# Causal attention: VectorE's maximum writes the masked scores of all rows to SBUF, the exponentials are taken there in place, keys stand in blocks of 32, and the engines' orders are rewritten

## The chip, the cores and the metric

The kernel runs on one core of one Trainium2 chip. The metric is device time in microseconds (us) of one launch. TensorE is PE in the profile (its weight loads are PEld), VectorE DVE, ScalarE ACT, GpSimd POOL, and SP issues the DMAs.

## The reference

Two layers over x of 4 batches, 1024 positions, 128 features. Layer 0 adds a causal softmax attention (16 heads of 64) and a gated feed-forward branch to x; layer 1 adds a linear attention and a mixture of experts. The change lies in layer 0's attention:

```python
q, k, v = jnp.split(qkv, [D, 2 * D], axis=-1)        # B, S, H, D = 4, 1024, 16, 64
logits = jnp.einsum('bqhd,bkhd->bhqk', q, k) / jnp.sqrt(D)
logits = jnp.where(jnp.tril(ones), logits, -0.7 * finfo.max)
probs = jax.nn.softmax(logits, axis=-1)
attn = jnp.einsum('bhqk,bkhd->bqhd', probs, v)
out = jnp.einsum('bqhd,hde->bqe', attn, out_w) + out_b
```

## The kernel before

The attention runs over 32 units; a unit is one batch and one pair of heads. In a unit the 1024 queries are eight rows of 128; row r needs 128 (r + 1) keys. For every row and both heads:

- PE places the scores in PSUM (`place_scores`): rows 7, 6, 5, 4 in the two-bank tile `both`, rows 0 with 1, 2 and 3 in `flips_all`. For rows 0 to 3 it then adds the causal mask by four small matmuls (L1062); for rows 4 to 7 DVE does it.
- DVE takes the negated row maximum (`maximum`): for rows 4 to 7 by one custom instruction per head (L712), which also writes the masked scores back to PSUM; for rows 0 to 3 by one TENSOR_REDUCE for both heads (L715). A small instruction that reads the accumulator follows each L712.
- ACT takes the exponentials from PSUM into `big` in SBUF, in an order of 32-key blocks (`softmax`, L549), with the row sum.
- DVE inverts the sums (`invert`, L726), POOL multiplies (`scale`, L468), DVE transposes 32x32 blocks in `big` (`turn`, L734).
- SP moves the blocks of one group of rows between partitions, from `big` to `across`, by 16 DMAs (`move`, L365). Group 0 is rows 0, 1, 6, 7 (semaphore `moved0`), group 1 rows 2 to 5 (`moved1`). A move starts when the last transpose of its group is done.
- PE multiplies the moved probabilities with the values (`weigh`, L1123) and projects (`join`, L1149). PE's unit u scores unit u and weighs unit u - 1; projections of unit u + 1 (L1021, L1034) stand between.

`big` and `across` hold one unit each. So nothing may be written to a group's part of `big` before the move of that group of the unit ahead has landed. In the kernel before, ACT's exponential is the first writer and waits for `moved`. Rows 7, 1, 0, 6 come first in a unit, then 2, 5, 3, 4; row 6 is the last of group 0 to be transposed, row 4 of group 1.

All orders are written out by hand in each engine's `unit`; every engine works in order. `BANK` says which PSUM bank a projection uses; the `Tally` lists count semaphores in the order of the code. At the end of a batch, POOL also computes five small instructions of the next layer's norm (`second_deviation`, L453 to L459, in units 10, 18 and 26), and DVE some statistics.

Of the kernel before, what the change touches and what calls it, by code (L numbers as in the profile page):

```python
# [92 lines left out]
BANK = {('v', 1): 1, ('qk', 1, 1): 2, ('qk', 0, 1): 0, ('qk', 0, 0): 1, ('qk', 1, 0): 2, ('v', 0): 2, ('o', 0): 0, ('o', 1): 1}  # L93
# [31 lines left out]
EARLY = (('qk', 1, 1), ('qk', 0, 0))  # L125
# [48 lines left out]
def layer0(block, sem, sbuf, kept, early, shared, b2_sb, x, qkv_w, qkv_b, out_w, out_b, w_gate, w_up, w_down, ln_w, ln_b, w_slow, w_out, Wg, b1, late):  # L174
# [15 lines left out]
                ((7, 0), -1), ((7, 1), -1), ((1,), -1), ((0,), -1), ((6, 1), -1), ((6, 0), -1), ((2,), -1), ((5, 0), -1), ((5,  # L190
                1), -1), ((3,), -1), ((4, 0), -1), ((4, 1), -1),
            ])
    exps_at = Tally([
                ((7, 0), 0), ((7, 1), 0), ((6, 1), 0), ((6, 0), 0), ((5, 0), 0), ((5, 1), 0), ((4, 0), 0), ((4, 1), 0),
            ])
    uses_at = [Tally([
                (('s', 4), 0), (('qk', 0, 1), 1), (('s', 6), 0), (('s', 5), 0), (('o', 0), -1),
            ], head=(), tail=(('o', 0),)),
               Tally([
                (('v', 1), 1), (('s', 4), 0), (('qk', 0, 0), 1), (('s', 6), 0), (('s', 5), 0), (('o', 1), -1),  # L200
            ], head=(), tail=(('o', 1),)),
               Tally([
                (('qk', 1, 1), 1), (('qk', 1, 0), 1), (('v', 0), 1),
# [5 lines left out]
                ((7, 0), 0), ((7, 1), 0), ((0, 1), 0), ((1, 0), 0), ((1, 1), 0), ((0, 0), 0), ((6, 0), 0), ((6, 1), 0), ((2,  # L209
                0), 0), ((2, 1), 0), ((5, 0), 0), ((5, 1), 0), ((3, 1), 0), ((3, 0), 0), ((4, 1), 0), ((4, 0), 0),  # L210
            ])
    recips_at = Tally([
                ((0,), -1), ((4,), -1), ((1,), -1), ((6,), -1), ((2,), -1), ((5,), -1), ((3,), -1),
# [7 lines left out]
    with ctx:  # L221
# [7 lines left out]
        ident_half = sb("ident_half", [P, 2, P], BF16)  # L229
        mask_half = sb("mask_half", [P, P], BF16)  # L230
        mask = sb("mask", [P, ROWS * P], BF16)
# [3 lines left out]
        spare = sb("spare", [P, 496])  # L235
# [22 lines left out]
        ident_made, const_step, halves_made, mask_made = sem("ident_made"), sem("const_step"), sem("halves_made"), sem("mask_made")  # L258
# [27 lines left out]
        def probs_of(row, h):  # L286

            return rows_at(row).rearrange("p b (j q) -> p b j q", q=64)[:, :, :, 32 * h:32 * (h + 1)]
# [5 lines left out]
        def scores_of(row, h):  # L294

            lo, hi = place_of(row)
            return (pair if step_of(row) < SMALL else flips)[h][:, lo:hi]

        def both_scores(row):

            lo, hi = place_of(row)
            return (both if step_of(row) < SMALL else flips_all)[:, :, lo:hi]

        def maximum_of(row, h):

            return (h,) if row in (4, 5, 6, 7) else ()
# [6 lines left out]
        def exponents_of(u, step, h):  # L313

            if step >= SMALL:
                return bank_kept[h], uses_at[h](u, "s", step)
            return probs_ready, exps_at(u, STEP_ROWS[step][0], h)
# [66 lines left out]
        def _(pool):  # L384
# [6 lines left out]
            pool.memset(mask_half[:], 0.0).then_inc(const_step, 1)  # L391
            pool.memset(ident_half[:], 0.0).then_inc(const_step, 1)
            pool.wait_ge(const_step, 4)
            for h in range(2):
                part = slice(D * h, D * (h + 1))
                if h:
                    pool.wait_ge(halves_made, 3)
                pool.affine_select(out=mask_half[part, :], in_=mask_half[part, :], compare_op=ALU.is_ge, fill=MASKED, base=0,
# [82 lines left out]

            def unit(u):
                scale(u, 7, 0)
                scale(u, 7, 1)
                scale(u, 0, 1)
                scale(u, 1, 0)
                scale(u, 1, 1)
# [2835 lines left out]
```

## Time and profile before

| | us |
|---|---|
| median of 3 runs (lowest, highest) | 1450.26 (1446.13, 1450.79) |
| the profiled execution | 1448.5 |
| its span, first to last instruction | 1446.7 |
| PE busy in the span | 1399.0 |
| DVE busy | 1253.5 |
| ACT busy | 930.7 |
| POOL busy | 970.6 |

The profiled execution is 1.8 us longer than its span and 1.8 us under the median. Busy time is a sum over stages of different kinds: the 32 units of attention fill the stretch from about 68 to 900 us, layer 1 the rest. The granted clock of TensorE is 0.995 of full speed over the span, so its 2.4 GHz level.

### The profile page before, as it was taken

The numbers are of one execution on the slowest core, as the hardware profiler recorded it, in microseconds if no ns is written. First come the engines' busy times: TensorE is split into PE (matmuls) and PEld (weight loads), VectorE is DVE, ScalarE is ACT, GpSimd is POOL, SyncE is SP. The second block draws the span as 40 slices with busy tenths as digits, with TensorE's granted clock in tenths as the row PEclk, the third lists the DMA queues.
The fourth block names the chain that finished last, engine by engine and source line by source line (L and its number), as shares of the span: only waits on it lengthen the run. The fifth ranks groups of instructions, "written<-read, shape, count | busy, mean of one in ns | idle before, by whom it ended". The sixth has DMA issues, their size and how long they took to land.

```text
span 1446.7 us, 28735 instructions
## 1 busy us (share of the span) xinstructions
PE 1399.0 (97%) x9794; PEld 854.0 (59%) x9794; DVE 1253.5 (87%) x2222; ACT 930.7 (64%) x1862; POOL 970.6 (67%) x758
## 2 busy tenths in 40 slices
PE   8989999999999999999999998999999999999998
PEld 6645555555555555555555554556767676776767
DVE  7578788888888888878888887689999999999997
ACT  3367677666776767767677775557665575657552
POOL 5145555556555556555646554659999999999895
PEclk9999999999999999999999998999999999999999
DMA  8057877867778688787877877400000000000000
GB/s 194 1 124 193 196 174 183 198 165 188 187 181 196 163 191 191 173 194 168 193 189 169 193 169 195 97 0 1 1 8 8 1 8 1 8 9 1 8 1 15
DMA packets 77147, 164.08 MB, mean 113 GB/s; under 512 B 31410, under 2 KB 43724, under 8 KB 77004
## 3 DMA queue, kind: packets, MB, share of 16 engines
q1 hardware_dynamic: 77004, 162.24, 47.1%
q8 instruction: 81, 1.33, 0.4%
q14 instruction: 62, 0.51, 0.1%
HBM read 9.08 MB, written 2.10 MB: 8 GB/s over the span
## 4 chain that ended last, share of the span: by engine, by line
PE 78%; DVE 9%; issue 6%; POOL 6%; ACT 1%; DVEq 0%; POOLq 0%; ACTq 0%
PE accum L1123 15%; PE both L1057 11%; PE both L2817 9%; PE flips_all L1057 5%; PE flips_all L2840 4%; PE flips_all L1149 4%; PE misc L1021 4%; PE flips_all L2829 3%; PE flips_all L1021 3%; PE flips_all L2877 2%; POOL big L468 2%; PE flips_all L1034 2%; PE accum L2829 2%; PE misc L1034 2%; PE accum L2840 2%
## 5 line engine op out<-in xcount | busy, mean ns | idle before, releaser
L468 POOL TENSOR_SCALAR big<-big,recip 128x384 f32<-128x384 f32 (+7 forms) x512 | 375.1, 748 | 401.4 <-DVE recip L726 401.0
L734 DVE STREAM_TRANSPOSE big<-big 128x896 f32<-128x896 f32 (+7 forms) x288 | 346.0, 1223 | 20.8 <-POOL big L468 20.4
L1123 PE MATMUL accum<-across,v_sb 128*64 128x256 f32 (+1 forms) x2560 | 283.3, 364 | 13.7 <-issue 13.4
L549 ACT ACTIVATE big<-both,neg_max 128x1024 f32<-128x1024 f32 (+3 forms) x256 | 243.1, 952 | 54.9 <-DVE neg_max L712 37.8
L712 DVE CUSTOM_DVE_ANT_0 both<-both,mask 128x1024 f32<-128x1024 f32 (+3 forms) x256 | 255.2, 1038 | 22.1 <-PE both L1057 19.5
L1123 PEld LDWEIGHTS accum<-across,v_sb 128*64 128x64 f32 x2560 | 178.8, 138 | 157.8 <-issue 92.9
L1057 PE MATMUL both<-qk_sb 64*128 64x512 f32 (+3 forms) x1024 | 212.9, 533 | 13.0 <-ACT big L549 11.2
L549 ACT ACTIVATE big<-flips_all,neg_max 128x256 f32<-128x256 f32 (+3 forms) x256 | 132.2, 525 | 101.2 <-DVE neg_max L715 80.8
L1625 POOL TENSOR_TENSOR prod<-xnT,qs 128x1024 f32<-128x1024 f32 (+3 forms) x32 | 180.2, 5638 | 8.3 <-DVE qs L2330 8.3
L2817 PE MATMUL both<-slow_sb,h_T 128*128 128x512 f32 x384 | 179.6, 594 | 0.0
L715 DVE TENSOR_REDUCE neg_max<-flips_all 128x2 f32<-128x512 f32 (+3 forms) x128 | 102.1, 818 | 87.7 <-PE flips_all L1062 86.7
L1057 PEld LDWEIGHTS both<-qk_sb 64*128 64x128 f32 x1024 | 92.0, 187 | 90.8 <-issue 90.8
L1617 POOL TENSOR_TENSOR prod<-xnT 128x1024 f32<-128x1024 f32 (+2 forms) x24 | 109.0, 4543 | 8.0 <-DVE xnT L2330 8.0
L2817 PEld LDWEIGHTS both<-slow_sb,h_T 128*128 128x128 f32 x384 | 69.6, 191 | 72.0 <-issue 67.7
L1057 PE MATMUL flips_all<-qk_sb 64*128 64x384 f32 (+3 forms) x512 | 101.2, 482 | 1.2 <-ACT qk_sb L528 0.9
L1663 POOL TENSOR_TENSOR terms<-terms 128x1024 f32<-128x1024 f32 x42 | 99.3, 2365 | 2.6 <-DVE terms L2418 0.7
L2840 PEld LDWEIGHTS flips_all<-w_qk,hid 128*128 128x128 f32 x736 | 87.9, 193 | 16.2 <-issue 10.5
L2840 PE MATMUL flips_all<-w_qk,hid 128*128 128x128 f32 x736 | 91.4, 278 | 2.6 <-ACT hid L1824 2.1
L2370 DVE TENSOR_REDUCE misc<-prod 128x16 f32<-128x1024 f32 (+3 forms) x32 | 90.1, 2817 | 1.4 <-POOL prod L1625 1.4
L1824 ACT ACTIVATE hid<-flips_all,columns 128x512 f32<-128x512 f32 x81 | 55.1, 684 | 54.5 <-PE flips_all L2829 46.6
L1878 ACT ACTIVATE e_buf<-both 128x1024 f32<-128x1024 f32 x64 | 65.4, 1021 | 35.3 <-PE both L2817 35.0
L480 POOL TENSOR_TENSOR x<-o_buf,x 128x512 f32<-128x512 f32 x64 | 80.2, 1274 | 8.7 <-ACT o_buf L575 8.7
(231 smaller groups left out, 2395.1 us busy)
## 6 DMA issues: line engine op xcount, KB each, us to landing
across<-big SPq DMA_DIRECT2D x1024, 144.0 KB, 2.5
out<-x SPq DMA_DIRECT2D x8, 256.0 KB, 2.3
x<-in_L_attn_x SPq DMA_DIRECT2D x3, 512.0 KB, 5.7
slow_sb<-in_L_attn_w_slow SPq DMA_DIRECT2D x3, 512.0 KB, 7.5
w_qk<-in_L_attn_qkv_w SPq DMA_DIRECT2D x2, 512.0 KB, 6.2
xn<-in_L_ffn_W SPq DMA_DIRECT2D x1, 1024.0 KB
x<-in_L_attn_x SPq DMA_DIRECT2D x2, 256.0 KB, 3.2
qs<-in_L_attn_qkv_w SPq DMA_DIRECT2D x1, 512.0 KB, 6.6
```

Of the source, the lines that this page charges most:

```text
L468: pool.tensor_scalar(part, part, recip[:, u % 2, SLOTS.index(row), h:h + 1], 0.0, ALU.mult, ALU.add).then_inc(scaled, 1)
L549: last = act.activation(probs_of(row, h).rearrange("p b j k -> p j b k"), scores_of(row, h).rearrange("p (j b k) -> p j b k", b=MOVES, k=3 ...
L712: last = dve.tensor_tensor_reduce(out=src, in0=src, in1=mask[:, P * (ROWS - 1 - row):], scale=-1.0, scalar=-MASKED, op0=ALU.add, op1=ALU.m ...
L715: last = dve.tensor_reduce(out=dst, in_=both_scores(row), axis=AX.X, op=ALU.max, negate=True)
L734: dve.transpose(part, part).then_inc(turned[group_of(row)], 1)
L1021: last = pe.matmul(pool_of[k][D * h:D * (h + 1), :], lhsT=w_qk[:, c, at:at + D], rhs=xnT[:, u // PAIRS, 512 * half:512 * (half + 1)], star ...
L1057: last[h] = pe.matmul(scores_of(row, h)[:, a - lo:z - lo], lhsT=q[part, P * row:P * (row + 1)], rhs=k[part, a - lo:z - lo], start=True, st ...
L1123: last = pe.matmul(dst, lhsT=values_of(u, j, h), rhs=keys_of(g, rows[n:n + 2], j, h), start=j == 0, stop=j == rows[n + 1])
L1617: pool.tensor_tensor(prod[s % 2][:, 0:s, :], ks[:, 0:s, :], ks[:, s:s + 1, :].broadcast_to([P, s, HD]), ALU.mult).then_inc(prod_ready, 1)
L1625: pool.tensor_tensor(prod[s % 2][:, s:2 * s + 1, :], ks[:, 0:s + 1, :], qs[:, s % 2:s % 2 + 1, :].broadcast_to([P, s + 1, HD]), ALU.mult). ...
L2817: last = pe.matmul(places[k][:, 512 * half:512 * (half + 1)], lhsT=h_T[:, P * s:P * (s + 1)], rhs=slow_sb[:, c, 512 * half:512 * (half + 1 ...
L2840: last = pe.matmul(places[k][:, P * s:P * (s + 1)], lhsT=hid[:, e % 2, j, P * s:P * (s + 1)], rhs=w2_sb[:, e, j, :], start=j == 0, stop=j ...
```

## The change

DVE's custom instruction now takes the maximum of all eight rows, one per head, and writes the masked, negated scores to the row's place in `big`. It therefore is the first writer of `big`, and waits for `moved` in place of ACT. ACT's exponential works in place in `big`. A PSUM bank is free after DVE's instruction, not after ACT's. To have the blocks of 32 keys in place already, PE reads the keys in an order of 32-blocks, so a row's scores leave PE in that order, in two halves of equal size for rows 4 to 7 (448 and 448 columns for row 6, before 512 and 384). The mask's matmuls for rows 0 to 3, their constants and POOL's instructions that made them are gone. The layout of `big` and `across` within a row is head by head.

```diff
             def maximum(u, row, *h):
-                dst = neg_max[:, u % 2, row, :]
-                if h:
-                    src = scores_of(row, *h)
-                    last = dve.tensor_tensor_reduce(out=src, in0=src, in1=mask[:, P * (ROWS - 1 - row):], scale=-1.0, scalar=-MASKED,
-                                                    op0=ALU.add, op1=ALU.min, accum_out=dst[:, h[0]:h[0] + 1])
-                else:
-                    last = dve.tensor_reduce(out=dst, in_=both_scores(row), axis=AX.X, op=ALU.max, negate=True)
-                last.then_inc(max_ready, 1)
+                if u:
+                    dve.wait_ge(moved[group_of(row)], 16 * MOVES * MOVES * u)
+                n = 32 * (row + 1)
+                for k in h or range(2):
+                    last = dve.tensor_tensor_reduce(out=probs_of(row, k).rearrange("p (c d) n -> p c d n", c=2), in0=scores_of(row, k),
+                                                    in1=mask[:, :, 32 * ROWS - n:].rearrange("p (c d) n -> p c d n", c=2),
+                                                    scale=-1.0, scalar=-MASKED, op0=ALU.add, op1=ALU.min,
+                                                    accum_out=neg_max[:, u % 2, row, k:k + 1])
...
             def softmax(u, row, h):
-                if u:
-                    act.wait_ge(moved[group_of(row)], 16 * MOVES * MOVES * u)
-                last = act.activation(probs_of(row, h).rearrange("p b j k -> p j b k"),
-                                      scores_of(row, h).rearrange("p (j b k) -> p j b k", b=MOVES, k=32), ACT.Exp, scale=-1.0 if maximum_of(row, h) else 1.0,
+                part = probs_of(row, h)
+                act.activation(part, part, ACT.Exp, scale=-1.0, bias=neg_max[:, u % 2, row, h:h + 1],
...
             def place_scores(u, row):
+                keys = k[:, 0:P * (row + 1)].rearrange("p (j b k) -> p b j k", b=MOVES, k=32)
+                halves = ((0, 2), (2, 4)) if step_of(row) < SMALL else ((0, 4),)
...
-                for half in range(2 * (step_of(row) >= SMALL)):
-                    for h in range(2):
-                        part = slice(D * h, D * (h + 1))
-                        last[h] = pe.matmul(scores_of(row, h)[:, P * row + D * half:P * (row + 1)], lhsT=ident_half[part, half, :],
-                                            rhs=mask_half[part, 0:P - D * half], start=False, stop=half == 1)
...
             def score(u, step):
-                        pe.wait_ge(*exponents_of(owner, before, h))
+                        pe.wait_ge(max_ready, maxima_at(owner, STEP_ROWS[before][0], h))
```

The orders change on every engine. On DVE, between the maxima of row 6 and the last transpose of group 0, before (`x2` is two instructions in sequence; a row with only `neg_max` reads an accumulator):

```order
L726 RECIPROCAL recip<-row_sum 128x2
L712 ISA both,neg_max<-both,mask 128x896
L712 ISA neg_max 128x1
L712 ISA both,neg_max<-both,mask 128x896
L712 ISA neg_max 128x1
L726 RECIPROCAL recip<-row_sum 128x4
L734 STREAM_TRANSPOSE big<-big 128x4x512
L734 STREAM_TRANSPOSE big<-big 128x4x64
L726 RECIPROCAL recip<-row_sum 128x2
L734 STREAM_TRANSPOSE big<-big 128x4x128
L715 TENSOR_REDUCE neg_max<-flips_all 128x2
L734 STREAM_TRANSPOSE big<-big 128x4x7x32 x2
```

And of the change, the same place of the program, from row 6's maxima on:

```order
L689 ISA big,neg_max<-both,mask 128x4x224
L689 ISA neg_max 128x1
L689 ISA big,neg_max<-both,mask 128x4x224
L689 ISA neg_max 128x1
L706 RECIPROCAL recip<-row_sum 128x4
L714 STREAM_TRANSPOSE big<-big 128x4x512
L706 RECIPROCAL recip<-row_sum 128x2
L714 STREAM_TRANSPOSE big<-big 128x4x64
L714 STREAM_TRANSPOSE big<-big 128x4x128
L714 STREAM_TRANSPOSE big<-big 128x4x224 x2
L689 ISA big,neg_max<-flips_all,mask 128x4x96
```

Row 2's maximum (before the one TENSOR_REDUCE between row 1's transpose and row 6's two) now stands behind row 6's transposes, and the inversion of row 6 (RECIPROCAL 128x2) one transpose earlier.

On POOL, where a batch has ended (unit 10), before; 7x32 is row 6, 3x32 row 2:

```order
L468 TENSOR_SCALAR big<-big,recip 128x4x7x32 x2
L453 TENSOR_TENSOR rstd<-var,eps 128x8
L454 TENSOR_SCALAR rstd<-var 128x8
L455 TENSOR_SCALAR neg<-var 128x8
L457 TENSOR_TENSOR rstd<-rstd,minus_half 128x2x8
L459 TENSOR_TENSOR shift<-rstd,neg 128x2x8
L468 TENSOR_SCALAR big<-big,recip 128x4x3x32 x2
```

And of the change; 224 is row 6, 192 row 5:

```order
L447 TENSOR_SCALAR big<-big,recip 128x4x224
L432 TENSOR_TENSOR rstd<-var,eps 128x8
L433 TENSOR_SCALAR rstd<-var 128x8
L434 TENSOR_SCALAR neg<-var 128x8
L436 TENSOR_TENSOR rstd<-rstd,minus_half 128x2x8
L438 TENSOR_TENSOR shift<-rstd,neg 128x2x8
L447 TENSOR_SCALAR big<-big,recip 128x4x224
```

The five norm instructions stood behind both of row 6's multiplications, and now stand between them.

On PE, from the first `weigh` of a unit (it waits for `moved0`) to row 6's scores, before:

```order
L1123 MATMUL accum<-across,v_sb 64x4x64 x4
L1057 MATMUL flips_all<-qk_sb 128x128 x2
L1062 MATMUL flips_all<-mask_half,ident_half 128x128 x2
L1062 MATMUL flips_all<-mask_half,ident_half 128x64 x2
L1057 MATMUL flips_all<-qk_sb 128x256 x2
L1062 MATMUL flips_all<-mask_half,ident_half 128x128 x2
L1062 MATMUL flips_all<-mask_half,ident_half 128x64 x2
L1057 MATMUL both<-qk_sb 128x512 x2
L1057 MATMUL both<-qk_sb 128x384 x2
```

And of the change:

```order
L1098 MATMUL accum<-across,v_sb 64x4x64 x4
L1038 MATMUL flips_all<-qk_sb 128x128 x2
L1038 MATMUL flips_all<-qk_sb 128x256 x2
L1038 MATMUL both<-qk_sb 128x448 x4
L1001 MATMUL misc<-xnT,w_qk 64x512 x2
```

The mask's eight matmuls are gone, and two projections that stood before the first `weigh` now follow row 6.

## Rows read from the trace of the kernel before

**Rows 1.** Windows, 400 to 600 us: length, busy us of each engine, clock, DMA share.
```profile
core 0: us, PE busy (x) PEld busy (x) DVE busy (x) ACT busy (x) POOL busy (x), PEclk, DMA share, GB/s
400.00:600.00 200.00, 196.57 (x1616) 107.53 (x1612) 170.59 (x295) 140.40 (x325) 113.58 (x143) 1.00 0.78 186
```

**Rows 2.** Timeline of DVE: row 7's first maximum in the first and last unit.
```profile
68.47 1.23 DVE L712 CUSTOM_DVE_ANT_0 both<-both,mask 128x1024 f32<-128x1024 f32 x1 [2.40 <-PE both L1057]
...
877.90 1.20 DVE L712 CUSTOM_DVE_ANT_0 both<-both,mask 128x1024 f32<-128x1024 f32 x1
```

**Rows 3.** One line, L365, 425 to 436 us: one move of group 0.
```profile
L365 SPq DMA_DIRECT2D across<-big x16: 507/591/833, 425.0 to 434.7; - x16
...
DMA to landing us min/median/max: 2.4/2.6/3.0
```

**Rows 4.** Timeline of ACT, the first exponential after it: start us, us, what.
```profile
437.37 1.11 ACT L549 ACTIVATE big<-both,neg_max 128x1024 f32<-128x1024 f32 x1
```

**Rows 5.** Timeline of DVE in that unit, from row 7's maximum to row 6's transposes.
```profile
435.94 1.20 DVE L712 CUSTOM_DVE_ANT_0 both<-both,mask 128x1024 f32<-128x1024 f32 x1
437.06 0.14 DVE L712 DVE_READ_ACCUMULATOR2_ANT neg_max<- 128x1 f32 x1
...
440.40 1.02 DVE L715 TENSOR_REDUCE neg_max<-flips_all 128x2 f32<-128x512 f32 x2 [2.02 <-PE flips_all L1062]
...
441.90 1.10 DVE L712 CUSTOM_DVE_ANT_0 both<-both,mask 128x896 f32<-128x896 f32 x1 [0.41 <-PE both L1057]
...
444.26 2.64 DVE L734 STREAM_TRANSPOSE big<-big 128x2048 f32<-128x2048 f32 x2
446.82 0.12 DVE L726 RECIPROCAL recip<-row_sum 128x2 f32<-128x2 f32 x1
446.87 0.69 DVE L734 STREAM_TRANSPOSE big<-big 128x512 f32<-128x512 f32 x1
447.48 0.92 DVE L715 TENSOR_REDUCE neg_max<-flips_all 128x2 f32<-128x768 f32 x1
448.32 2.08 DVE L734 STREAM_TRANSPOSE big<-big 128x896 f32<-128x896 f32 x2
```

**Rows 6.** The chain of work in order of time, 437 to 442 us: start, us, what.
```profile
437.65 1.51 PE accum L1123 x16
439.16 0.42 PE flips_all L1057 x4
439.58 0.09 PE flips_all L1062 x4
439.67 0.51 PE flips_all L1057 x4
440.18 0.09 PE flips_all L1062 x4
440.27 1.58 PE both L1057 x8
```

**Rows 7.** Timeline of POOL, row 6's two multiplications of that unit.
```profile
447.04 2.00 POOL L468 TENSOR_SCALAR big<-big,recip 128x896 f32<-128x896 f32 x2 [1.18 <-DVE recip L726]
```

**Rows 8.** Groups by line and shape, 300 to 700 us: count, busy us, mean ns.
```profile
L712 DVE CUSTOM_DVE_ANT_0 both<-both,mask 128x640 f32<-128x640 f32 x32 | 25.7, 844 | 1.6 <-PE both L1057 0.4
...
L549 ACT ACTIVATE big<-flips_all,neg_max 128x256 f32<-128x256 f32 x30 | 14.0, 470 | 17.1 <-DVE neg_max L715 17.1
```

**Rows 9.** Groups by line, whole span: in layer 1, an exponential in SBUF, a Relu from PSUM.
```profile
L1880 ACT ACTIVATE e_buf<-e_buf 128x1024 f32<-128x1024 f32 x64 | 67.7, 1057 | 2.0
L1878 ACT ACTIVATE e_buf<-both 128x1024 f32<-128x1024 f32 x64 | 65.4, 1021 | 35.3 <-PE both L2817 35.0 <-DVE xnT L2330 0.3
```

**Rows 10.** Timeline of POOL in unit 10: first norm instruction, next multiplication.
```profile
345.97 0.20 POOL L453 TENSOR_TENSOR rstd<-var,eps 128x8 f32<-128x8 f32 x1
...
350.06 0.59 POOL L468 TENSOR_SCALAR big<-big,recip 128x384 f32<-128x384 f32 x1
```

**Rows 11.** One move of group 1 (line L365, 410.66 to 424 us), and ACT behind it.
```profile
L365 SPq DMA_DIRECT2D across<-big x16: 507/592/1456, 410.7 to 421.2; - x16
...
423.71 0.58 ACT L549 ACTIVATE big<-flips_all,neg_max 128x384 f32<-128x384 f32 x1 [1.95 <-DMA across<-big]
```

More of the change, by code:

```diff
@@ L294, in scores_of @@
         def scores_of(row, h):
+            n = 32 * (row + 1)
+            if step_of(row) < SMALL:
+                return pair[h].rearrange("p (c w) -> p c w", c=2)[:, :, 0:2 * n].rearrange("p c (d n) -> p c d n", d=2)
             lo, hi = place_of(row)
[L297 to L306, printed above, removed]
+            return flips[h][:, lo:hi].rearrange("p (c d n) -> p c d n", c=2, d=2)
         def use_of(u, *key):
@@ L313, in exponents_of @@
         def exponents_of(u, step, h):
-            if step >= SMALL:
-                return bank_kept[h], uses_at[h](u, "s", step)
-            return probs_ready, exps_at(u, STEP_ROWS[step][0], h)
+            return probs_ready, max(exps_at(u, row, h) for row in STEP_ROWS[step])
         def done(u):
@@ L1050, in place_scores @@
                 q, k = qk_sb[:, u % 2, 0, :], qk_sb[:, u % 2, 1, :]
[L1051 removed]
                 last = [None, None]
[L1053 to L1054 removed]
+                keys = k[:, 0:P * (row + 1)].rearrange("p (j b k) -> p b j k", b=MOVES, k=32)
+                halves = ((0, 2), (2, 4)) if step_of(row) < SMALL else ((0, 4),)
+                for a, z in halves:
                     for h in range(2):
[L1056 to L1063 removed]
+                        part, dst = slice(D * h, D * (h + 1)), scores_of(row, h)
+                        dst = dst[:, a // 2, :, :] if step_of(row) < SMALL else dst
+                        last[h] = pe.matmul(dst, lhsT=q[part, P * row:P * (row + 1)], rhs=keys[part, a:z, :, :], start=True, stop=True)
                 return last
@@ L1129, in keys_of @@
             def keys_of(g, rows, j, h):
[L1131 removed]
+                lo, n = start_of(rows[0]), 32 * (rows[0] + 1)
                 if j <= rows[0]:
[L1133 to L1134 removed]
+                    at, w = lo + n * h + 32 * j, 2 * n + 32 * h
+                    first = min(at, PIECES - 2 * w)
+                    two = across[g][:, :, first:first + 2 * w].rearrange("p a (i w) -> p a i w", i=2)
+                    return two[:, :, :, at - first:at - first + 32]
+                at = lo + 2 * n + (n + 32) * h + 32 * j
                 return across[g][:, :, at:at + 32].unsqueeze(2)
```

165 lines of the change are left out of this document (72 added, 93 removed).

## The prediction

> **What bounds the kernel now.** I began with the busy time of a stretch of attention. There PE is busy for 196.57 of 200 us, DVE for 170.59, and the DMA engines for 78% [rows 1]. A PE at 98% looks like the bound. The Trainium skill (Trainium Kernel Development and Optimization, Performance Expectations) says that matmul busy time is a bad measure, because matmuls are pipelined, and that weight loads are a better one; they fill 107.53 of the 200 us. So I looked for the wait that ends last in a unit.
>
> A unit lasts 26.11 us in the mean: row 7's first maximum starts at 68.47 us in the first unit and at 877.90 us in the last, 31 units later [rows 2]. In one unit the 16 DMAs of group 0 start at 425.0, and the last is issued at 434.7 and lands 2.6 us on, at 437.3 [rows 3]. ACT's exponential of row 7 starts at 437.37 [rows 4], though its maximum was ready at about 437.2 [rows 5]: it waits for the landing. PE turns to the same moved data at 437.65 [rows 6]. From there the path runs through PE (weigh, small rows, row 6) to 441.85, DVE's maxima of row 6 from 441.90, the transposes of rows 7, 0, 1, row 2's maximum, and row 6's transposes, which end at 448.32 + 2.08 = 450.40 [rows 5]. Then the next move starts. So a ring of 12.3 us of move and 13.1 us of work behind it makes 25.4 us; a move of 13.0 us, as group 1 shows (410.7 to 423.71 [rows 11]), makes 26.1, the mean. The ring is the bound, with PE close to it.
>
> **The change, part by part.** All is counted from the landing of group 0. The wait for it goes from ACT to DVE. What is queued behind DVE's wait is every maximum, inversion and transpose. Before, DVE had from row 6's last transpose (450.40, or 425.0 one unit earlier) to row 7's maximum at 435.94, that is 10.9 us of work. Row 2's maxima now come on top (0.84, from 447.48 to 448.32 [rows 5]) and row 3's two are dearer by some 0.15 than one reduction, so 11.9 us. That lies under the move's 12.3 to 13.0, and DVE can start row 7 when the data lands.
>
> *Row 6's scores.* PE ends them at 441.85, 4.55 us after the landing. Two sets of mask matmuls, 0.09 each, leave this path [rows 6]: 4.37. Keys in blocks of 32 cost nothing by the nearest rows: weigh already reads such blocks, 896 columns in 1.51 us, against 1.58 for the 896 contiguous columns of row 6 [rows 6]. The equal halves have the same columns.
>
> *Small maxima.* Rows 1 and 0 were two reductions, and are now four custom instructions that must end before row 6's. The shortest custom in the trace takes 0.844 us for 640 elements [rows 8], and 1.20 for 1024 [rows 5]; about 1.0 ns an element gives 0.46 for 256 and 0.33 for 128. One starts 1.12 after the other though it lasts 1.20, so 0.09 of each is hidden [rows 5]: 2 x (0.37 + 0.24) = 1.21. Nothing hidden, and 0.14 for each read of the accumulator, gives 2 x (0.46 + 0.33 + 0.28) = 2.13. They start where the reductions did, 440.40, 3.10 after the landing, less 0.18. By the first price they end at 4.13, with row 7's inversion at 4.25, under row 6's scores; I take it, since it is what this very instruction does in the larger rows. By the second they end at 5.05 (5.17 with the inversion) and cost 0.75.
>
> *Row 6's maxima and the small rows' inversion*: 441.90 to 444.26, 2.36, so from 4.42 (0.05 after PE) to 6.78. The destination is SBUF instead of PSUM; no row shows this instruction so, and I take it as equal.
>
> *Transposes.* Rows 7 and 0 fill 444.26 to 446.82. Row 1 with 512 elements fills 0.61, and row 6's two of 896 fill 2.08, so row 0 with 256 is about 0.34 and row 7 is 2.22 [rows 5]. Row 7 ends at 9.00, and row 6's inversion follows at once. ACT must have row 6's exponentials by then. Its first exponential of row 7 can start at 1.4, and the two take 1.15 each, to 3.7. The four small ones start at 4.3, and at 0.47 for 256 elements [rows 8] and some 0.37 for 128 take 1.7; one eviction of 0.7 follows, then row 6's two at about 1.04: 8.8. For the source in SBUF an exponential of 1024 takes 1.057 us, a Relu from PSUM 1.021 [rows 9], so I added 0.036 to each and some 0.14 in all for the four; this makes 8.9. It fits by a tenth. Should it not, each 0.1 late costs 3 us in all.
>
> *A new wait.* POOL starts 0.22 after the inversion (446.82 to 447.04) and takes 1.00 for each head of row 6 [rows 5, 7]. Before, row 1's transpose and row 2's maximum stood between and hid this. Now rows 0 and 1 do, 0.34 + 0.61 = 0.95, against 0.22 + 1.00 + 0.05: row 6's first transpose starts at 10.27, not 10.0. Two transposes, 2.08, end at 12.35.
>
> So 13.10 becomes 12.35: 0.75 us a unit, times 31 units, is 23.3 us. If the POOL wait were nothing, it is 1.02 a unit, 31.6. With the dear small maxima it is zero.
>
> *The norm on POOL.* In units 10, 18 and 26 five small instructions run from 345.97 to 350.06, 4.09 us [rows 10]. Before, both of row 6's multiplications were ahead of them, and what waited was row 2, off the ring. Now the second head of row 6 stands behind them, its transpose with it, and so the whole ring: 3 x 4.09 = 12.3 us on the path.
>
> *Group 1.* Its data must land before row 2's maximum, or DVE stops. The move starts after row 4's transpose, and lands 13.0 us later at the most that these rows show [rows 11]. DVE comes to row 2 0.4 to 1.1 us of waiting and 12.35 us of work after that transpose: 12.8 to 13.5. A wait of 0.2 is taken up by DVE's slack ahead of row 7. I cost it at nothing.
>
> *Off the ring.* A bank is free one exponential earlier, and PE drops four sets of mask matmuls, 0.36 us; both move PE further under the ring. Removing POOL's constants ahead of the first unit, and the new bank table, I cost at nothing: the first unit's DVE waits for PE, not POOL [rows 2]. Layer 1 is not touched.
>
> **The sum.** 1448.5 (the profiled execution; its span of 1446.7 and 1.8 around it) - 23.3 + 12.3 = 1437.5. The median of before is 1.8 higher, which I leave in the range: 1438.
>
> **The rivals.**
>
> *Slower: the four small maxima.* If nothing of one hides under the next, they take 2.13, row 6's maxima start 0.75 later, and the gain of a unit is gone while the norm's 12.3 stay: 1461. It decides from about 1.9 us on for the four, where a unit gains 0.2 and the time passes 1454.6. For it speaks a rule of the Trainium skill (VectorE: DVE Perf Modes, The DRAIN you can't avoid): the next Vector instruction does not start until the pipe of the one before is empty. By that rule the sum would be 1461. The trace does not agree for long instructions: the accumulator is read at 437.06, while the maximum lasts from 435.94 for 1.20, to 437.14 [rows 5]. No row shows short ones.
>
> *A larger gain.* The norm's instructions don't hold the ring, because a unit that starts late catches up, or because POOL's wait is hidden: 1448.5 - 23.3 = 1425; with the wait hidden too, 1417. Against it: nothing in a ring can catch up, unless moves get shorter than 12.3.
>
> *No change.* ACT comes late with row 6. It has a tenth to spare; 0.4 late makes 0.35 a unit, 10.9 us, which the norm eats up: 1450. For it speaks the thin margin, and that DVE waits longer for row 7's data than ACT did, so all of ACT's work is behind it; against it that ACT's evictions of projections stand behind row 6 now, all but one.
>
> *PE is the bound after all.* Then the four sets of masks alone, 4 x 0.09 = 0.36 a unit, give 11.5 over 32 units: 1437. It is the same time for another reason, and the trace would tell: no wait of DVE for a DMA.
>
> **How the numbers follow.** Forecast, with PE's case, 1431 to 1445: 0.52. Larger gain, 1415 to 1431: 0.18. No change: 0.14. Slower: 0.16. Runs of before spread from 1446.13 to 1450.79, and 0.3% (4.4 us) is about what can be told from no change here; the forecast and the larger gain are faster by that, 0.70. The range of 8 in 10 is 1420 to 1456: it leaves out the best of the larger gains and the worst of the slower case. The forecast alone is 1431 to 1445.
>
> **What would show it.** In the profile after: DVE's first maximum of row 7 waits for the DMA, 0.4 to 1.1 us in most units, and ACT no longer does; mean unit 25.75 us (26.11 - 0.75 + 12.3 / 31); 12.35 us from landing to the end of row 6's transposes; a wait of DVE for POOL of about 0.3 us ahead of row 6's transpose, and of 4 us in units 10, 18 and 26; small maxima under 0.40 us apart; an exponential of 1024 elements at 1.06 to 1.15 us. I am wrong if group 1's landing stops DVE for longer than 0.5 us, if PE's scores wait for DVE, or if the custom instruction costs more with SBUF as destination.

## The result, and the profile after

The changed kernel takes 1434.84 us (median of 7 runs, 1429.64 to 1439.25); the kernel before, run beside it on the same chip, 1449.93 (7 runs, 1443.62 to 1450.79). The ratio is 0.9909, with a 95% interval of 0.9891 to 0.9927. The profiled execution takes 1435.5 us, its span is 1433.8.

The windows of the stretch of [rows 1], after the change:

```profile
400.00:600.00 200.00, 191.74 (x1496) 105.93 (x1494) 174.09 (x387) 142.74 (x326) 116.17 (x149) 0.98 0.78 185
```

PE is busy 4.8 us less than in [rows 1], DVE 3.5 more, and the mean granted clock is 0.98, not 1.00. A loss of clock was not in the forecast.

DVE's timeline of one unit, from row 7's maximum to row 2's, answers to [rows 5] (start, us, what; in brackets the idle time before it and what ended that):

```profile
433.23 1.23 DVE L689 CUSTOM_DVE_ANT_0 big<-both,mask 128x1024 f32<-128x1024 f32 x1 [1.90 <-DMA across<-big]
434.38 0.08 DVE L689 DVE_READ_ACCUMULATOR2_ANT neg_max<- 128x1 f32 x1
434.38 1.22 DVE L689 CUSTOM_DVE_ANT_0 big<-both,mask 128x1024 f32<-128x1024 f32 x1
...
435.58 0.42 DVE L689 CUSTOM_DVE_ANT_1 big<-flips_all,mask 128x256 f32<-128x256 f32 x1
...
435.93 0.42 DVE L689 CUSTOM_DVE_ANT_1 big<-flips_all,mask 128x256 f32<-128x256 f32 x1
...
436.28 0.29 DVE L689 CUSTOM_DVE_ANT_1 big<-flips_all,mask 128x128 f32<-128x128 f32 x1
...
436.49 0.29 DVE L689 CUSTOM_DVE_ANT_1 big<-flips_all,mask 128x128 f32<-128x128 f32 x1
436.70 0.08 DVE L689 DVE_READ_ACCUMULATOR2_ANT neg_max<- 128x1 f32 x1
436.92 0.17 DVE L706 RECIPROCAL recip<-row_sum 128x2 f32<-128x2 f32 x1
437.67 1.09 DVE L689 CUSTOM_DVE_ANT_1 big<-both,mask 128x896 f32<-128x896 f32 x1 [0.59 <-PE both L1038]
...
439.79 2.28 DVE L714 STREAM_TRANSPOSE big<-big 128x2048 f32<-128x2048 f32 x1
442.00 0.12 DVE L706 RECIPROCAL recip<-row_sum 128x2 f32<-128x2 f32 x1
442.04 1.01 DVE L714 STREAM_TRANSPOSE big<-big 128x256 f32<-128x256 f32 x2
443.26 2.10 DVE L714 STREAM_TRANSPOSE big<-big 128x896 f32<-128x896 f32 x2 [0.21 <-POOL big L447]
445.41 0.56 DVE L689 CUSTOM_DVE_ANT_1 big<-flips_all,mask 128x384 f32<-128x384 f32 x1
```

DVE now stands where ACT stood and waits for the landing. Its four small maxima (256, 256, 128, 128 elements) follow each other by 0.35 and 0.21 us, without a gap. Row 6 waits 0.59 for PE, and the first transpose of row 6 waits 0.21 for POOL. The transposes end at 443.26 + 2.10 = 445.36.

ACT in the same unit: the exponentials from SBUF, and row 6's, which come in good time for the transposes.

```profile
434.50 1.15 ACT L529 ACTIVATE big<-big,neg_max 128x1024 f32<-128x1024 f32 x1 [3.33 <-DVE neg_max L689]
...
437.33 0.39 ACT L529 ACTIVATE big<-big,neg_max 128x128 f32<-128x128 f32 x1
...
440.31 1.03 ACT L529 ACTIVATE big<-big,neg_max 128x896 f32<-128x896 f32 x1
```

Row 7's first maximum in the first and the last unit, which answers to [rows 2]:

```profile
69.74 1.23 DVE L689 CUSTOM_DVE_ANT_0 big<-both,mask 128x1024 f32<-128x1024 f32 x1 [2.40 <-PE both L1038]
...
872.01 1.23 DVE L689 CUSTOM_DVE_ANT_0 big<-both,mask 128x1024 f32<-128x1024 f32 x1 [1.54 <-DMA across<-big]
```

The 31 units between take 802.27 us, before 809.43: 7.2 less. Ahead of them 1.3 us are lost (in the runs below, kernels that begin like the changed one reach this point at 67.9 to 69.7 us, so this is within their scatter); behind the last of them stand 1433.8 - 872.0 = 561.8 us, before 568.8: 7.0 less. So only about half of the gain lies in the ring that the forecast spoke of.

### The profile page after: what moved, and what is told of

Same layout as the page of the kernel before. It is cut to its first block and busy times, and to the rows that moved or that the text cites. A ratio compares the mean times of both kernels' runs of the same rounds, so it can differ in the third digit from the quotient of the medians.

```text
span 1433.8 us, 27832 instructions
## 1 busy us (share of the span) xinstructions
PE 1372.5 (96%) x9282; PEld 843.2 (59%) x9282; DVE 1264.4 (88%) x2606; ACT 933.8 (65%) x1862; POOL 967.2 (67%) x750
## 3 DMA queue, kind: packets, MB, share of 16 engines
q8 instruction: 77, 1.26, 0.4%
## 5 line engine op out<-in xcount | busy, mean ns | idle before, releaser
L447 POOL TENSOR_SCALAR big<-big,recip 128x768 f32<-128x768 f32 (+7 forms) x512 | 372.7, 746 | 350.1 <-DVE recip L706 349.6
L529 ACT ACTIVATE big<-big,neg_max 128x256 f32<-128x256 f32 (+7 forms) x512 | 391.2, 765 | 169.7 <-DVE neg_max L689 169.5
L1098 PE MATMUL accum<-across,v_sb 128*64 128x256 f32 (+1 forms) x2560 | 281.0, 367 | 16.2 <-issue 15.6
L689 DVE CUSTOM_DVE_ANT_1 big<-both,mask 128x896 f32<-128x896 f32 (+2 forms) x192 | 175.6, 952 | 20.2 <-PE both L1038 20.0
L1038 PEld LDWEIGHTS both<-qk_sb 64*128 64x128 f32 x1024 | 98.5, 190 | 106.7 <-issue 87.4
L689 DVE CUSTOM_DVE_ANT_1 big<-flips_all,mask 128x256 f32<-128x256 f32 (+3 forms) x256 | 112.3, 485 | 25.1 <-PE flips_all L1038 21.7
L1038 PE MATMUL flips_all<-qk_sb 64*128 64x384 f32 (+3 forms) x512 | 96.9, 476 | 10.4 <-DVE neg_max L689 8.8
L689 DVE CUSTOM_DVE_ANT_0 big<-both,mask 128x1024 f32<-128x1024 f32 x64 | 75.8, 1221 | 29.6 <-DMA across<-big 16.5
L2816 PEld LDWEIGHTS flips_all<-w_qk,hid 128*128 128x128 f32 x736 | 87.1, 192 | 16.2 <-issue 10.5
L529 ACT ACTIVATION_READ_ACCUMULATOR big<-big,neg_max 128x1 f32 x512 | 95.8, 187 | 0.0
```

Source lines behind the costliest of these rows:

```text
L447: pool.tensor_scalar(part, part, recip[:, u % 2, SLOTS.index(row), h:h + 1], 0.0, ALU.mult, ALU.add).then_inc(scaled, 1)
L529: act.activation(part, part, ACT.Exp, scale=-1.0, bias=neg_max[:, u % 2, row, h:h + 1], accum_out=row_sum[:, u % 2, SLOTS.index(row), h:h ...
L689: last = dve.tensor_tensor_reduce(out=probs_of(row, k).rearrange("p (c d) n -> p c d n", c=2), in0=scores_of(row, k), in1=mask[:, :, 32 * ...
L1038: last[h] = pe.matmul(dst, lhsT=q[part, P * row:P * (row + 1)], rhs=keys[part, a:z, :, :], start=True, stop=True)
L1098: last = pe.matmul(dst, lhsT=values_of(u, j, h), rhs=keys_of(g, rows[n:n + 2], j, h), start=j == 0, stop=j == rows[n + 1])
L2816: last = pe.matmul(places[k][:, P * s:P * (s + 1)], lhsT=hid[:, e % 2, j, P * s:P * (s + 1)], rhs=w2_sb[:, e, j, :], start=j == 0, stop=j ...
```

## The experiments

**The theory** is that of the prediction: a ring of the move of group 0 and the work behind its landing, up to the end of row 6's transposes, bounds a unit. Rivals: PE bounds it, and all that counts is what PE has to do; or the orders of the engines make the gain, whatever is waited for. The table is worked out from the traces: the move is first issue to last landing, both legs of work are medians over 28 units (the third to the thirtieth), the mean unit is the time between row 7's first maximum in the first and last unit, divided by 31.

| run | us | move, group 0 | landing to end of row 6's transposes | from there to end of row 4's | mean unit |
|---|---|---|---|---|---|
| before | 1449.9 | 12.84 | 13.03 | 11.01 | 26.11 |
| after | 1434.8 | 12.55 | 12.49 | 12.08 | 25.88 |
| norm_late | 1418.6 | 12.66 | 12.42 | 12.08 | 25.36 |
| pe_awake | 1430.4 | 12.55 | 12.42 | 12.08 | 25.80 |
| pad_ring | 1429.2 | 12.63 | 12.65 | 11.84 | 25.59 |
| pad_off | 1425.7 | 12.72 | 12.27 | 12.51 | 25.62 |
| order_alone | 1468.6 | 12.80 | 13.78 | 12.62 | 26.75 |
| row2_early | 1492.9 | 12.50 | 14.58 | 10.71 | 27.47 |
| small_first | 1420.8 | 12.48 | 12.30 | 12.10 | 25.35 |
| free_late | 1476.0 | 12.78 | 13.98 | 12.75 | 27.27 |
| masks_out | 1439.3 | 12.78 | 12.82 | 11.02 | 25.88 |
| load_behind | 1443.0 | 12.71 | 13.03 | 11.01 | 26.12 |
| half_late | 1407.3 | 12.24 | 12.38 | 12.08 | 25.05 |
| fewer_dmas | 1398.5 | 9.82 | 14.63 | 12.10 | 24.77 |

### The norm on POOL

norm_late, on the changed kernel: POOL's five norm instructions behind both multiplications of row 6.

```diff
                 scale(u, 6, 1)
+                scale(u, 6, 0)
                 if u > PAIRS and u % PAIRS == 2 and u < UNITS:
                     second_deviation(u // PAIRS - 1)
-                scale(u, 6, 0)
```

> The changed kernel, with POOL's five norm instructions of units 10, 18 and 26 behind both of row 6's multiplications, as before. Ring theory (a unit is one move of group 0 plus 12.3 us of work behind its landing; whatever stands on that work is paid in full): the three long periods of 31.2, 30.5 and 31.3 us fall to the ordinary 24.9, so 18 us less than the changed kernel's 1434.8: 1417. If the price were only the 4.09 us of the instructions, 12.3 less: 1422.5. If PE's own work were the bound, POOL's order would not matter: 1435.

Measured: 1418.64 us; ratio to before 0.9798 (0.9771 to 0.9824). The ring's reckoning holds, and the size is above the 12.3 of the prediction: 16.2 us. What the trace of the changed kernel shows at the first of the three places, on POOL, DVE and PE:

```profile
336.21 0.20 POOL L432 TENSOR_TENSOR rstd<-var,eps 128x8 f32<-128x8 f32 x1
...
337.09 2.93 POOL L436 TENSOR_TENSOR rstd<-rstd,minus_half 128x16 f32<-128x16 f32 x1
...
340.30 1.01 POOL L447 TENSOR_SCALAR big<-big,recip 128x896 f32<-128x896 f32 x1
```
```profile
341.35 1.11 DVE L714 STREAM_TRANSPOSE big<-big 128x896 f32<-128x896 f32 x1 [3.96 <-POOL big L447]
```
```profile
343.54 1.37 PE L1038 MATMUL flips_all<-qk_sb 64*128 64x512 f32 x4 [3.12 <-DVE neg_max L689]
345.40 2.50 PE L1038 MATMUL both<-qk_sb 64*128 64x320 f32 x8 [0.50 <-DVE neg_max L689]
347.84 4.20 PE L1098 MATMUL accum<-across,v_sb 128*64 128x256 f32 x24
```
```profile
344.00:352.00 8.00, 7.50 (x38) 3.84 (x36) 6.50 (x18) 5.82 (x16) 4.09 (x6) 0.57 0.97 232
```

DVE waits 3.96 us for the second head, as reckoned. PE then stands 3.12 us for row 2's maximum, and in the 8 us behind that its granted clock is 0.57: most of them at 1.2 GHz. The same 24 matmuls that take 2.60 elsewhere take 4.20, and row 4's eight scores 2.50, not 1.35. So these three units take 31.23, 30.48 and 31.33 us (norm_late: 24.39, 25.15, 25.58), some 5.8 above an ordinary one, of which about 3.75 is the wait (3.96, less the 0.21 of every unit).

pe_awake, to take the fall of the clock by itself: the changed kernel, with six matmuls into an unused bank, in these three units alone, where PE would stand.

```diff
+                if u > PAIRS and u % PAIRS == 2 and u < UNITS:
+                    pe.wait_ge(bank_kept[2], use_of(u + 1, "qk", 0, 1)[1])
+                    for _ in range(3):
+                        for h in range(2):
+                            pe.matmul(misc[D * h:D * (h + 1), :], lhsT=w_qk[:, 0, D * h:D * (h + 1)], rhs=xnT[:, 0, 0:512],
+                                      start=True, stop=True)
```

> The changed kernel with the norm where the change put it, and in units 10, 18 and 26 PE runs three pairs of 512-column matmuls into an unused bank while it would wait for row 2's maximum (about 2.6 of the 3.1 us that it waits in unit 10). If the part of the three long periods beyond 4.09 us comes from TensorE's granted clock, which falls to 0.5 behind that wait: the clock stays at 1.00, the periods fall from about 31 to 29, and the time by 6 us to 1429. If it comes from elsewhere: 1435 or more.

Measured: 1430.4 us; 0.9873 (0.9849 to 0.9897). The interval still touches that of the changed kernel, so the time alone would not settle it. The trace of pe_awake does, in PE's timeline and the same window:

```profile
343.42 2.74 PE L1155 MATMUL misc<-xnT,w_qk 128*64 128x512 f32 x12
346.71 1.13 PE L1038 MATMUL flips_all<-qk_sb 64*128 64x512 f32 x4 [0.55 <-DVE neg_max L689]
```
```profile
344.00:352.00 8.00, 6.72 (x44) 3.02 (x40) 7.14 (x21) 5.23 (x13) 2.56 (x4) 1.00 0.63 150
```

With PE at work through the wait, the clock stays at 1.00 (2.4 GHz), and the three units take 28.46, 28.46 and 29.38: 6.7 us less in all, although DVE's longest wait for POOL is still 4.0. The time shows 4.4 of them; the median unit is 25.32 here and 25.16 in the changed kernel. With the clock held, the three together still stand 10.8 us above three such units: that is the wait by itself.

### Is it the ring?

Both on norm_late, which has no stall of its own: pad_ring scores row 1 a second time, on the ring; pad_off half of row 3, off it (row 3's scores are made while the next move runs). Each adds 256 columns a head to PE. The diff is that of pad_ring; pad_off has `row == 3` in its first line.

```diff
                 for row in STEP_ROWS[step]:
+                    if row == 1:
...
+                        for h in range(2):
...
+                            pe.matmul(dst, lhsT=q[part, P * row:P * (row + 1)], rhs=keys[part, 0:(4 if row == 1 else 2), :, :], start=True, stop=True)
                     last = place_scores(u, row)
```

> As norm_late, and PE scores row 1 twice (256 columns more for each head, 0.43 us a unit), between the landing of group 0 and row 6's scores. Ring theory: 0.43 x 32 = 13.6 us over norm_late. PE-bound theory: the same 13.6 us.

> As norm_late, and PE does half of row 3's scores twice: the same 256 columns for each head, 0.43 us a unit, but behind row 6 and so off the ring. Ring theory: PE waits about 0.5 us a unit for the landing and takes it from there, so 0 to 3 us over norm_late. PE-bound theory: 13.6 us over norm_late, as at the other place.

Measured: pad_ring 1429.24 (0.9862, 0.9837 to 0.9888), 10.6 over norm_late, of 13.6; pad_off 1425.67 (0.9839, 0.9812 to 0.9867), 7.0 over it. The second is a miss for both: not free, and not the full price. The two intervals overlap, and in the traces the pads cost the same: 0.23 us a unit at the first place, 0.26 at the second. So this pair doesn't tell the ring from PE. In the totals of waits from 300 to 700 us, of norm_late and then of pad_off (us, times, longest), it shows where row 3's padding lands:

```profile
DVE big L689 <- PE flips_all L1038: 8.9, 23, 0.6
```
```profile
DVE big L689 <- PE flips_all L1038: 16.4, 29, 1.0
```

DVE waits 0.5 us a unit more for row 3's scores, and the second leg grows from 12.08 to 12.51. That leg and the move run side by side: in norm_late the landing comes 0.57 us behind row 4's last transpose in the median, in pad_off 0.16. What PE does there is thus on a path of nearly the same length. That alone doesn't make the 0.26, though: by the means over the 28 units the first leg grew by 0.06, and the move, which the pad does not touch, by 0.24 (12.55 to 12.79). Single moves take 11.9 to 14.4 us; why these were longer is not shown.

### Which part of the change pays?

order_alone, on the kernel before: only DVE's new order on the ring (row 6's inversion ahead of row 0's transpose, row 2's maximum behind row 6's transposes).

```diff
-                turn(u - 1, 0)
                 invert(u - 1, 1)
+                turn(u - 1, 0)
                 turn(u - 1, 1)
-                maximum(u - 1, 2)
                 turn(u - 1, 6, 0)
                 turn(u - 1, 6, 1)
+                maximum(u - 1, 2)
...
```

> The kernel before, data path untouched, with only DVE's order in the ring as the change has it: row 6's inversion ahead of row 0's transpose, row 2's maximum behind row 6's transposes. Ring theory: the work behind the landing falls from 13.0 to about 12.45 us (12.27 and two sets of mask matmuls, 0.18), until PE's own 25.36 us a unit bounds it: 0.4 to 0.55 us a unit, 12 to 17 us less than the kernel before, 1433 to 1438. If the gain came from the data path (earlier free banks, no mask matmuls, exponentials in place): no change, 1450.

Measured: 1468.59; 1.0129 (1.0112 to 1.0147). A clear miss: the shorter chain makes the old kernel slower. One wait is in its totals from 300 to 700 us that the kernel before does not have:

```profile
PE flips_all L1057 <- ACT big L549: 17.1, 15, 1.5
```

There a bank comes free with ACT's exponential. Row 2's maximum comes later, its exponential with it, and PE stands for the bank that row 3's scores need, in every unit. PE is too near to the length of a unit to make that good. 21 of the 31 units now last between 26.56 and 26.60 us, though their moves differ: the move no longer sets the unit, that loop of PE, DVE and ACT does.

free_late, on norm_late, is the counterpart: all of the change, but the banks of `both` (rows 7 to 4) free with the exponential, as before; those of rows 0 to 3 stay free with DVE's maximum.

```diff
-                        pe.wait_ge(max_ready, maxima_at(owner, STEP_ROWS[before][0], h))
+                        pe.wait_ge(probs_ready, exps_at(owner, STEP_ROWS[before][0], h))
```

> The changed kernel with the norm's five instructions behind both multiplications of row 6 (the run norm_late, 1418.6), and PE's scores wait for ACT's exponential of the row that held the bank, as before the change, not for DVE's maximum. The ring theory: row 6's scores come free with row 7's second exponential, about 3.7 us behind the landing, where PE comes for them at about 2.7; 1.0 us a unit or 31 us over norm_late, and up to 45 if row 4's scores are held by 1.0 as well: 1450 to 1464. The rival, that the earlier release of a bank is worth nothing and the shorter chain of DVE is all: no change, 1417 to 1421.

Measured: 1476.04; 1.0183 (1.0157 to 1.0209): 57 us over norm_late and slower than before. The direction is the theory's; the size is above its 31 to 45. In one unit, ACT's last instruction for row 7, and PE's scores of row 6:

```profile
457.23 0.19 ACT L529 ACTIVATION_READ_ACCUMULATOR big<-big,neg_max 128x1 f32 x1
```
```profile
457.82 1.77 PE L1038 MATMUL both<-qk_sb 64*128 64x448 f32 x8 [1.58 <-DVE neg_max L689]
```

PE stands 1.58 us, where I reckoned 1.0: it starts 0.4 after the end of the accumulator's read, not at the exponential's end. The profile names DVE as releaser, but DVE's maximum of row 7 was long done by then (it ended 1.7 us earlier); the wait is for ACT. The first leg grows by 1.56, the second by 0.67.

row2_early, on the changed kernel: row 2's maximum back ahead of row 6's transposes, so that DVE comes to the data of group 1 earlier.

```diff
+                maximum(u - 1, 2)
                 turn(u - 1, 6, 1)
                 turn(u - 1, 6, 0)
-                maximum(u - 1, 2)
...
```

> The changed kernel, with DVE's maximum of row 2 back between row 1's and row 6's transposes. In the changed kernel it is the instruction that waits for the move of group 1. Ring theory: it comes to its place 10.0 us behind the landing of group 0, the data of group 1 lands at about 11.5 to 12.3, so DVE stands 1.5 to 2.3 us with row 6's transposes behind it, and its own 0.95 us less the 0.2 of waiting for POOL comes on top: 2.3 to 3 us a unit, 1505 to 1530. If a wait of DVE were harmless there: 0.75 a unit, 1458.

Measured: 1492.85; 1.0291 (1.0268 to 1.0314). Right in direction, but below the range of 1505 to 1530. DVE's groups from 300 to 700 us (count, busy, mean ns, idle before them) say why:

```profile
L689 DVE CUSTOM_DVE_ANT_1 big<-flips_all,mask 128x384 f32<-128x384 f32 x30 | 15.5, 556 | 23.4 <-PE flips_all L1038 15.3 <-DMA across<-big 8.2
```

23.4 us over 15 units are 1.56 a unit, and the two maxima themselves put 1.0 on the leg. But only a third of the 23.4 is the landing of group 1, which I had named; two thirds are row 2's scores, which PE makes late in the new order.

small_first, on norm_late: PE scores rows 0 and 1 ahead of the first `weigh`.

```diff
-                weigh(u - 1, 0, (0, 0, 2), (2, 0, 2))
                 score_small(u, 4)
+                weigh(u - 1, 0, (0, 0, 2), (2, 0, 2))
```

> As norm_late, and PE scores rows 0 and 1 ahead of the first weigh of a unit instead of behind it, so that they don't wait for the landing. Ring theory: row 6's scores then end at about 4.05 us behind the landing instead of 4.35 to 4.4, because row 7's maxima hold them: 0.3 us a unit, 10 us less than norm_late. If PE comes too late to do them before the landing, or another wait steps in: no change against norm_late.

Measured: 1420.83; 0.9804 (0.9789 to 0.9819): no change. PE came to row 6's scores earlier and met a bank that was not yet free. The totals of waits, of norm_late, then of small_first:

```profile
PE both L1038 <- DVE neg_max L689: 3.4, 9, 0.6
```
```profile
PE both L1038 <- DVE neg_max L689: 11.5, 22, 0.9
```

masks_out, on the kernel before:

```diff
...
-                for half in range(2 * (step_of(row) >= SMALL)):
+                for half in range(0):
```

> The kernel before, with the sixteen mask matmuls of rows 0 to 3 in each unit left out (the causal mask of these four rows is not applied, nothing else changes). The ring theory: two sets of 0.09 us go from the path between landing and row 6's scores, 0.18 us a unit or 5.6 us over 31 units, and what PE drops in all, 0.36 us a unit, is the most: 6 to 11 us under before, so 1437 to 1443. Landing to the end of row 6's transposes goes from 13.15 to about 12.97. If the whole gain of the change lies in the orders of the engines, nothing changes: 1447 to 1449.

Measured: 1439.28; 0.9930 (0.9909 to 0.9950), 11.5 us less. That is 0.5 above the 6 to 11 that were expected, and it is just what the prediction's rival, PE as the bound, gives for the masks. The trace is nearer to the ring: landing to row 6's transposes falls by 0.21 (0.18 reckoned), and the mean unit by 0.23, where PE drops 0.36. That makes 7.1 of the 11.5; the rest lies outside the 31 units or within the spread of the runs. Of the 0.75 us that norm_late's units are shorter than before's, this is a third.

### The gain behind the attention

load_behind, on the kernel before: in the last unit SP issues the loads of the next weights behind that unit's moves, not ahead of them.

```diff
+                move(u - 1, 0)
+                move(u - 1, 1)
                 if u == UNITS - 1:
...
                     sp.dma_start(w2_sb, W2.rearrange("x (j p) e -> p x j e", p=P)).then_inc(experts_loaded, 16)
...
-                move(u - 1, 0)
-                move(u - 1, 1)
```

> The kernel before, with the next layer's two weight loads of the last unit issued behind that unit's moves instead of ahead of them. They held the move of group 0 in unit 30 from 866.97 to 869.30 us, PE then waited 3.8 us, and the granted clock was 0.83 from 880 to 900 us. If that is where the changed kernel gained 7 us behind the last unit's first maximum (its loads go out before the move is due): 2.3 us for the delay alone, up to 7 with the clock, 1443 to 1448. If the 7 us came from layer 1: 1450.

Measured: 1442.99; 0.9962 (0.9946 to 0.9977). SP's queue, in the kernel before and in the changed one:

```profile
866.48 0.83 SPq L376 DMA_DIRECT2D w_qk<-in_L_ffn_W  x1
867.36 1.84 SPq L378 DMA_DIRECT2D b_sb<-in_L_ffn_b  x1
869.30 20.73 SPq L365 DMA_DIRECT2D across<-big  x32
```
```profile
856.77 0.83 SPq L368 DMA_DIRECT2D w_qk<-in_L_ffn_W  x1
857.65 1.91 SPq L370 DMA_DIRECT2D b_sb<-in_L_ffn_b  x1
859.66 10.34 SPq L357 DMA_DIRECT2D across<-big  x16
```

The loads go to W2's and b2's place, which the profile names w_qk and b_sb. Before, they wait for the last unit's projections, and the move stands behind them on SP's queue: row 6's transposes are done at 866.97, the move starts at 869.30, and later DVE waits 7.17 us for PE, at 887.49. The windows of 880 to 900 us, before and after:

```profile
880.00:900.00 20.00, 15.79 (x107) 8.98 (x107) 12.07 (x23) 10.31 (x26) 6.29 (x9) 0.83 0.60 142
```
```profile
880.00:900.00 20.00, 18.72 (x150) 10.93 (x147) 16.63 (x32) 13.49 (x27) 10.65 (x14) 1.00 0.75 178
```

In the changed kernel the projections stand earlier in PE's order (the new order behind row 6's scores and the new bank table), and the loads go at 856.8. They still hold the move, but for 1.16 us and not 2.33: row 6's transposes are done at 858.50, the move starts at 859.66. PE then waits 1.25 us, before 3.83, and the clock stays at 1.00. In load_behind the move is not held at all, PE waits 1.63, and the same window shows:

```profile
880.00:900.00 20.00, 17.19 (x149) 10.58 (x151) 16.83 (x31) 14.06 (x36) 9.88 (x14) 1.00 0.91 233
```

Behind the last first maximum load_behind has 564.1 us, before 568.8, after 561.8: this edit alone gives 4.7, in a trace of each. What else stands in the 7.0 was not tried.

### What bounds the kernel next

half_late, on norm_late:

```diff
-                        sp.dma_start(across[g][32 * b:32 * (b + 1), a, :], runs[g][32 * a:32 * (a + 1), b, :]).then_inc(moved[g], 16)
+                        sp.dma_start(across[g][32 * b:32 * (b + 1), a, 0:PIECES // (1 + (u > 0))], runs[g][32 * a:32 * (a + 1), b, 0:PIECES // (1 + (u > 0))]).then_inc(moved[g], 16)
```

> The run norm_late (1418.6), but from unit 1 on each of the 16 DMAs of a move carries only the first half of its 1152 columns; the other half of the probabilities isn't moved, and weigh reads what the first unit left there. Nothing else changes, instructions least of all. The ring theory: a move falls from 12.5 us to some 6 to 8, the ring to about 19 to 21, and the next bound shows. By the windows that is PE, some 24.2 us a unit, 1.1 under the present 25.36: 34 us less, 1380 to 1395. The rival, that PE or the leg of DVE from row 6's transposes to row 4's bounds the changed kernel already: no change, 1414 to 1422.

Measured: 1407.27; 0.9704 (0.9688 to 0.9720), between the two expectations. Its premise was wrong. The moves' line in norm_late, then in half_late (ns of one issue, least, median, most):

```profile
L357 SPq DMA_DIRECT2D across<-big x20: 507/592/1866, 426.6 to 440.9; - x20
```
```profile
L357 SPq DMA_DIRECT2D across<-big x21: 507/591/1247, 424.7 to 440.5; - x21
```

With half the bytes an issue takes the same 0.59 us, and the move is 12.24, not 6 to 8. It is as long as its sixteen issues and one landing: in norm_late 10.1 us from the first issue to the last and 2.5 to the landing (means). The DMA engines' busy share said nothing about that: the windows of norm_late, then half_late, show 0.80 and 0.39.

```profile
400.00:600.00 200.00, 194.41 (x1536) 107.77 (x1532) 179.56 (x400) 145.51 (x335) 116.81 (x149) 1.00 0.80 190
```
```profile
400.00:600.00 200.00, 195.63 (x1542) 107.90 (x1540) 180.11 (x404) 147.20 (x339) 117.42 (x150) 1.00 0.39 97
```

fewer_dmas therefore takes issues away:

```diff
-                for k in range(MOVES):
+                for k in range(MOVES - (u > 0)):
...
```

> The run norm_late (1418.6), but from unit 1 on the last 4 of the 16 DMAs of each move are not issued (a quarter of the probabilities isn't moved) and the waits count 12. In half_late half the bytes left a move at 12.2 us where 12.55 stood before, with an issue every 0.59 us as before, so what lasts is the issues. The ring theory: the move falls by 4 x 0.59 = 2.4 us to about 10.2, the ring to 22.6, and the next bound shows. By the windows that is PE, some 24.2 us a unit: 1.1 under 25.36, 35 us less, 1380 to 1395. The rival, that PE, with what it waits for DVE, bounds norm_late already at about 25: no more than half_late gained, 1402 to 1412.

Measured: 1398.47; 0.9647 (0.9624 to 0.9670). That is 3.5 us above the range of the ring theory and as much under that of the rival. The move falls by 2.8 us (2.4 reckoned), no wait of DVE for a DMA is left from 300 to 700 us, and the windows of 400 to 600 show the next bound:

```profile
400.00:600.00 200.00, 197.96 (x1569) 109.00 (x1567) 182.99 (x407) 150.27 (x345) 119.93 (x155) 1.00 0.62 147
```

PE fills 197.96 of 200 us, and the median unit is 24.39 us, where 24.2 was reckoned; batch ends make the mean 24.77. That PE alone is this bound is not shown: DVE's way from row 7's maximum to row 6's transposes (12.13, median) and on to row 4's (12.10), with its waits for PE and POOL, fills 24.23 of the 24.39. So the ring, with a median unit of 25.15 in norm_late, is 0.8 us above the next bound, and the ring is what the move's issues make it.

## Why the prediction was right

The forecast was 1438, the time is 1434.84, and the mechanism was in the main the one forecast; two terms were mis-sized, in opposite directions, and that the time came so near is luck.

- **The ring's gain**: forecast 0.75 us a unit, 23.3 in all. norm_late, which has the change without the stall, shows 26.11 - 25.36 = 0.75, 23.4 in all. The parts fit less well. The leg behind the landing was to fall from 13.10 to 12.35; its median falls from 13.03 to 12.42, by 0.61 (12.27 is the commonest value). The move, which was to stay, falls by 0.18, from 12.84 to 12.66, and why is not shown. What I had wrong about it is its independence: order_alone and free_late show that the shorter chain of DVE pays only because the bank comes free with DVE's maximum. I costed that at nothing ("off the ring"); without it the change loses.
- **Small maxima**: 1.21 was forecast for the four, and 435.58 to 436.70 is 1.12. The slower rival is refuted. By the sentence of the Trainium skill that the prediction put beside it (VectorE: DVE Perf Modes, The DRAIN you can't avoid) each would begin behind the end of the one before; the trace has 0.35 between starts of instructions of 0.42. The same section goes on that a next instruction which is not held starts earlier; the prediction left that out, and the trace fits it.
- **ACT in time**: its exponentials from SBUF are 1.15 for 1024 elements, 1.11 in [rows 4], so 0.04 dearer, as reckoned from layer 1. Row 6's end at 441.34, 8.2 us after the landing; 8.9 was forecast, and the rival of no change needed more than 9.0.
- **POOL's wait**: 0.21 where 0.3 was forecast.
- **The norm on POOL**: forecast 12.3, the wait and no more. It is 16.2. The step that failed is "3 x 4.09": it counted the wait of the ring and not that PE, which waits too, comes back at half its clock. This is shown by the windows and by pe_awake: with the clock held the three units together stand 10.8 us above ordinary ones, without that 17.6.
- **The end**: forecast nothing; 7.0 us less. I looked at SP's queue within a unit and not at the one place where other loads stand in it; on the kernel before, load_behind gains 4.7 there.
- **The sum**: -23.4 + 16.2 + 1.3 - 7.0 = -12.9, which is the difference of the spans, 1446.7 and 1433.8. The -11.0 of the forecast came near because +3.9 of the norm and -5.7 of the two ends nearly cancelled, which nothing in the prediction foresaw.
- **The rival that PE bounds it** gives nearly the same time, and PE is only 0.8 us away. Against it: fewer DMAs alone, with PE's work as it was, make norm_late 20 us faster. Within the changed kernel the two share the units: from 300 to 700 us row 7's first maximum waits for the landing in eight of sixteen units, 6.9 us in all, where "most" was forecast; in seven it waits for PE's scores of row 7, and once for nothing. With two waits of row 2 for group 1 the totals (us, times, longest) are:

```profile
DVE big L689 <- DMA across<-big: 7.6, 10, 1.9
```

- **The signs of being wrong**: of the three that the prediction named, the dearer custom instruction did not come: 1.22 to 1.23 us for 1024 elements into SBUF, 1.20 to 1.26 before. Two came, small. The landing of group 1 stopped DVE for over 0.5 us in one unit of that stretch, and PE's scores in `both` waited for DVE six times:

```profile
650.60 0.56 DVE L689 CUSTOM_DVE_ANT_1 big<-flips_all,mask 128x384 f32<-128x384 f32 x1 [0.61 <-DMA across<-big]
```
```profile
PE both L1038 <- DVE neg_max L689: 2.6, 6, 0.6
```

The best version is norm_late, with 1418.64 us: 16 less than the changed kernel, by moving one line.

## What to carry to other kernels

Before costing a reordering, write down for each buffer who frees it: a chain that is shorter on one engine can make a later free on another, and pay or lose by that alone. When a stall hits the ring, add what the engine that waits longest loses afterwards, not only the wait; and go through each in-order queue once at the seams of the program, where rare work stands in it. A move's length is to be split into issues and bytes before either is cut.

## What the runs showed of the hardware

- A DMA of 32 partitions took 0.59 us to issue with 4.6 KB a partition and with half of that; sixteen of them in a row make the move, and when the DMA engines' busy share went from 0.80 to 0.39, a move became 0.4 us shorter.
- After a wait of 3.12 us PE's granted clock stood at 0.50 to 0.72 for some 8 us, and matmuls took up to 1.85 times as long; with matmuls in that wait it stayed at 1.00.
- Vector instructions that accumulate started 0.07 to 0.08 us before the recorded end of the one ahead, also when short (0.35 us apart at 256 elements, which take 0.42; 0.21 at 128, which take 0.29).
- The Trainium skill (Perfetto Trace Analysis, DMA Optimizations) says that balancing DMAs across the engines that can issue them may help where descriptor generation is the bottleneck. Whether that is what fills the 0.59 us of an issue here, and whether it would help, no run here shows.
